# Expert stage of a mixture-of-experts layer: output scaled between the two gating operations, a third buffer of gated values, ScalarE's half of the weights copied behind its activations

## The chip, the cores and the metric

The kernel runs on one core of one Trainium2 chip. The metric is the device time of the whole program in microseconds (us), as the median of several executions. One execution was also recorded by the hardware profiler; every row below is from that one. A core has five engines with a queue of instructions each: TensorE (PE, its weight loads apart as PEld), VectorE (DVE), ScalarE (ACT), GpSimd (POOL) and SyncE (SP). They work in parallel, each in the order of its own program, and wait for each other on semaphores.

## The reference

The model is a small hybrid network over `x` of shape (4, 1024, 128), float32: attention, a mixture-of-experts feed-forward, a state-space layer, and the feed-forward again, each on a layer norm of `x` and added to it. The change touches only the two feed-forwards:

```python
logits = xf @ gate_w + gate_b
scores = jax.nn.softmax(logits.astype(jnp.float32), axis=-1)
top_vals, top_idx = jax.lax.top_k(scores, TOPK)          # TOPK = 2 of 16 experts
cw = (one_hot(top_idx, N_EXPERTS) * top_vals[..., None]).sum(axis=1)
h = jnp.einsum('td,edh->teh', xf, w1) + b1               # 128 -> 176
g = jnp.einsum('td,edh->teh', xf, w3) + b3
a = jax.nn.silu(h) * g
y = jnp.einsum('teh,ehd,te->td', a, w2, cw) + cw @ b2    # 176 -> 128
```

The 4096 tokens go to two experts each, so 8192 rows; sorted by expert and padded to tiles of 128 they make at most 80 tiles.

## The kernel before, in words

`hybrid_kernel` runs its phases one after another. Each feed-forward is `route_and_share` (which sorts token rows into a DRAM array `slots` by expert) and then `experts`, the stage that the change touches. In the trace its tiles carry the tag `f1e_` in the first feed-forward and `f2e_` in the second.

`experts` goes through N = 80 tiles of 128 rows. All engines run a loop over the tiles that is written out by hand, without a scheduler: the order of instructions on an engine is the order of the code. For one tile *i*, whose expert is known only at run time, the work is:

- SP loads the 128 rows (`xs`, a ring of 12).
- DVE and ACT each copy one half (186 columns) of the expert's first-layer weights and biases from the array of all experts to a fixed place, `w13`: the *left half* by DVE (L1529), the *right half* by ACT (L1490). Ahead of either stands a `value_load`, a load of the expert's number from memory into a register of that engine's sequencer (L1528, L1489); it shows as TENSOR_LOAD, FUSED_REGOPS and SEQ_ASSERT. `w13` is a ring of W_RING = 3.
- PE transposes the rows (L1457), ACT copies the transpose to `xsT` (L1500).
- PE makes three *hidden* products: L1467 (first 128 columns of the silu part), L1468 (its last 48 and the last 48 of the linear part), L1469 (first 128 of the linear part). Float32 matmuls show as two passes each.
- ACT applies Silu to the two pieces (L1510, L1511).
- DVE multiplies in the linear part: the *first gating operation* (L1543, 128 partitions) and the *second* (L1546, 48 partitions). They write `aT`, a pair of buffers; the second one raises semaphore `a`.
- PE makes the *output product* (L1478, two matmuls with two passes each, from `aT` and the expert's second-layer weights), after its own `value_load` (L1470).
- DVE *scales* the output by the routing weight (L1553) into `y`, and POOL scatters it to DRAM (L1440).

The order on each engine inside one step *i* of its loop before the change:

- PE: transpose of *i*, hidden products of *i*-1, output product of *i*-3 (waits for `a` of *i*-3 and for the scaling of *i*-4, as they share one bank of PSUM).
- ACT: right half of *i*+1, `xsT` of *i*, the two Silu of *i*-1.
- DVE: left half of *i*+2, the two gating operations of *i*, scaling of *i*-2.

A half of tile *m* may be copied when the gating of tile *m* - W_RING is done (`act.wait_ge(s["a"], i - W_RING + 1)`, L1488 and L1527), since the place is the same; the first gating operation of tile *i* may write its `aT` when the output product of tile *i*-2 has read it (L1540).

## Time and profile before

| | |
|---|---|
| median of 3 runs | 1409.42 us (1407.84 to 1410.43) |
| profiled execution | 1409.57 us |
| its span (first to last instruction) | 1407.9 us |
| PE matmul busy over the span | 1111.6 us (79%) |
| DVE busy | 922.1 us (65%) |
| ACT busy | 678.3 us (48%) |
| POOL busy | 450.9 us (32%) |
| expert stages, by the page's groups | two, of 80 tiles each |

Busy time is when the engine's own instructions ran; the shares are over a program with several quite different phases, so they say little of one phase. The two expert stages take about 190 us each, over a quarter of the span together. In slices of 35 us that lie wholly in the stages the page shows PE at 7 or 8 tenths, DVE at 5 and ACT at 4 or 5; no engine is at 9.

### The profile page before, as it was taken

Reading aid. Unit: us, or ns where it says so; the run is one execution under the profiler, and the core shown is the slowest. Engines: PE = TensorE matmul, PEld = TensorE weight load, DVE = VectorE, ACT = ScalarE, POOL = GpSimd, SP = SyncE. Lnnn points to the kernel's source line nnn. Section 1 sums busy time; section 2 is a strip of 40 time slices with the busy share of each in tenths; the row PEclk is TensorE's granted clock in tenths of the full one; section 3 lists DMA queues with packets and bytes.
Section 4 is the critical chain, followed back from the end, with each engine's and each line's share of the span. In section 5 each row is a group of like instructions: output and inputs, shape, how many; then the busy total and the mean of one; then the engine's idle time right before and its main releaser. Section 6 shows DMA issues by size and latency. Waiting matters only on the chain. (4 is left out here: it accounts for less than half of the span.)

```text
span 1407.9 us, 24821 instructions
## 1 busy us (share of the span) xinstructions
PE 1111.6 (79%) x7000; PEld 645.5 (46%) x7000; DVE 922.1 (65%) x2693; ACT 678.3 (48%) x1461; POOL 450.9 (32%) x558
## 2 busy tenths in 40 slices
PE   5755799999999999988798478785375984887881
PEld 3533334444444444434555366664234653666661
DVE  4896878888888888843667255554636673555552
ACT  5553056666666666665462245453302641454550
POOL 1244112212222122220177244443300574344444
PEclk9985589999999999999899799998567996999995
DMA  2014223322243222200013122221200122222216
GB/s 73 23 57 124 48 43 69 68 43 36 67 75 75 42 50 42 50 10 3 6 52 82 49 60 59 61 59 60 96 0 1 39 69 58 60 58 61 58 51 189
DMA packets 90992, 78.29 MB, mean 56 GB/s; under 512 B 24950, under 2 KB 76455, under 8 KB 90827
## 3 DMA queue, kind: packets, MB, share of 16 engines
q1 hardware_dynamic: 81386, 57.14, 17.7%
q0 software_dynamic: 9216, 19.02, 4.1%
q8 instruction: 62, 1.02, 0.3%
q10 hardware_dynamic: 256, 0.53, 0.2%
q14 instruction: 72, 0.58, 0.2%
HBM read 48.78 MB, written 30.59 MB: 56 GB/s over the span
## 5 line engine op out<-in xcount | busy, mean ns | idle before, releaser
L903 DVE TENSOR_REDUCE b_mx<-b_ps_sm 128x1 f32<-128x512 f32 (+3 forms) x768 | 380.2, 551 | 64.8 <-PE b_ps_sm L819 36.4
L782 ACT ACTIVATE b_probs<-b_ps_sm 128x1024 f32<-128x1024 f32 (+3 forms) x384 | 290.8, 808 | 197.7 <-PE b_ps_sm L857 197.1
L835 PE MATMUL b_ps_o<-b_probs,v 128*9 128x512 f32 (+3 forms) x1536 | 161.9, 494 | 0.5 <-POOL b_probs L763 0.3
L763 POOL TENSOR_SCALAR_AFFINE_SELECT b_probs<-b_probs 128x512 f32<-128x512 f32 x128 | 81.2, 634 | 203.0 <-ACT b_probs L782 203.0
L815 PE MATMUL b_ps_sm<-b_k_stack,b_q_stack 72*128 72x512 bf16 (+1 forms) x480 | 144.1, 341 | 1.2
L1440 POOL DMA_INDIRECT parted<-f2e_y,f2e_xs x80 | 76.6, 957 | 123.3 <-DVE f2e_y L1553 123.3
L1440 POOL DMA_INDIRECT parted<-f1e_y,f1e_xs x80 | 76.6, 957 | 121.1 <-DVE f1e_y L1553 121.1
L819 PE MATMUL b_ps_sm<-b_maskneg,b_ident_b 128*128 128x128 bf16 x512 | 115.0, 230 | 0.0
L857 PE MATMUL b_ps_sm<-b_q_stack,b_k_stack 75*128 75x512 bf16 (+1 forms) x480 | 110.5, 327 | 0.0
L1148 POOL DMA_INDIRECT slots<-f2rows,f2slot x64 | 63.2, 987 | 120.4 <-ACT f2rows L1232 101.2
L815 PE MATMUL b_ps_sm<-k_stack,q_stack 72*128 72x512 bf16 (+3 forms) x288 | 89.7, 362 | 11.1 <-POOL b_maskneg L737 10.1
L815 PEld LDWEIGHTS b_ps_sm<-b_k_stack,b_q_stack 72*128 72x128 bf16 x480 | 45.5, 100 | 107.9 <-DVE b_mx L903 70.1
L1478 PE MATMUL f2e_ps<-w,f2e_aT 128*128 x320 | 59.0, 309 | 35.4 <-DVE f2e_y L1553 35.4
L1148 POOL DMA_INDIRECT slots<-f1rows,f1slot x64 | 63.7, 995 | 70.0 <-ACT f1rows L1232 50.8
L1478 PE MATMUL f1e_ps<-w,f1e_aT 128*128 x320 | 57.4, 303 | 35.7 <-DVE f1e_y L1553 35.7
L1490 ACT COPY f2e_w<-w 128x186 f32 x80 | 27.7, 347 | 103.9 <-DVE f2e_aT L1546 86.6
L1490 ACT COPY f1e_w<-w 128x186 f32 x80 | 27.7, 347 | 103.9 <-DVE f1e_aT L1546 85.2
L857 PE MATMUL b_ps_sm<-q_stack,k_stack 75*128 75x512 bf16 (+3 forms) x288 | 68.5, 336 | 3.2 <-ACT b_probs L782 1.7
L748 POOL CAST b_max_parts<-b_top 128x32 bf16<-128x32 f32 x32 | 6.7, 209 | 196.4 <-DVE b_top L909 195.4
L1478 PEld LDWEIGHTS f2e_ps<-w,f2e_aT 128*128 128x128 f32 x320 | 43.9, 198 | 50.1 <-issue 50.1
L1478 PEld LDWEIGHTS f1e_ps<-w,f1e_aT 128*128 128x128 f32 x320 | 42.5, 192 | 50.3 <-issue 50.3
L819 PEld LDWEIGHTS b_ps_sm<-b_maskneg,b_ident_b 128*128 128x128 bf16 x512 | 52.4, 102 | 22.2 <-issue 3.8
(320 smaller groups left out, 2175.2 us busy)
## 6 DMA issues: line engine op xcount, KB each, us to landing
b_k_stack<-k_parts SPq DMA_DIRECT2D x30, 192.0 KB
b_q_stack<-q_parts SPq DMA_DIRECT2D x90, 64.0 KB
f1e_xs<-slots SPq DMA_DIRECT2D x80, 65.0 KB, 1.8
f2e_xs<-slots SPq DMA_DIRECT2D x80, 65.0 KB, 1.8
f1e_back<-parted SPq DMA_DIRECT2D x4, 1024.0 KB, 9.4
f2e_back<-parted SPq DMA_DIRECT2D x4, 1024.0 KB, 9.2
k_stack<-k_parts SPq DMA_DIRECT2D x18, 192.0 KB
q_stack<-q_parts SPq DMA_DIRECT2D x54, 64.0 KB
```

Source lines behind the costliest of these rows:

```text
L748: nc.gpsimd.tensor_copy(max_parts[:, part, :], left).then_inc(s["mx_chain"], 1)
L763: nc.gpsimd.affine_select(out=blk, in_=blk, compare_op=ALU.is_ge, fill=0.0, base=0, pattern=[[0, G], [1, P]], channel_multiplier=-1).then_ ...
L782: nc.scalar.activation(probs[:, i % 3, 2 * hp:2 * hp + 2, 0:w], ps_s[:, hp, :, 0:w], ACT.Exp, scale=SCALE).then_inc(s["exp"], 1)
L815: mm = nc.tensor.matmul(out, q_stack[r][0:KROWS, j, qt * P:(qt + 1) * P], k_stack[r][0:KROWS, j, c:c + keys], start=True, stop=not on_diag ...
L819: mm = nc.tensor.matmul(out[:, keys - P:keys], ident_b[:, :], maskneg[:, :], start=False, stop=True, skip_group_check=True)
L835: mm = nc.tensor.matmul(ps_o[32 * j:32 * j + HD + 1, lo - hf * HALFQ:HALFQ], keep.v[:, b * NT + kb, g * G + j, :], probs[:, i % 3, j, 0:w] ...
L857: mm = nc.tensor.matmul(ps_s[:, hp, jj, 0:w], k_stack[r][0:SROWS, j, kb * P:(kb + 1) * P], q_stack[r][0:SROWS, j, lo:lo + w], start=True, ...
L903: nc.vector.tensor_reduce(mx[:, u % 2, c // HALFQ, j * NT + qt:j * NT + qt + 1], ps_sm[:, bank_of[at], 0:keys], AX_X, ALU.max).then_inc(s[ ...
L1148: nc.gpsimd.indirect_dma_start(out=slots_dram, out_offset=bass.IndirectOffsetOnAxis(ap=keep.slot[:, k, t:t + 1], axis=0), in_=keep.rows[:, ...
L1440: nc.gpsimd.indirect_dma_start(out=parted_dram, out_offset=bass.IndirectOffsetOnAxis(ap=where, axis=0), in_=y[:, i % Y_RING, :], in_offset ...
L1478: mm = nc.tensor.matmul(ps[:, 1, 0:D], aT[:, j % 2, c, :], w2[:, bass.ds(e * (2 * D) + c * D, D)], start=(c == 0), stop=(c == 1))
L1490: nc.scalar.copy(w13[:, i % W_RING, W_CUT:WROW], stored[:, bass.ds(e * WROW + W_CUT, WROW - W_CUT)]).then_inc(s["w_right"], 1)
```

## The change

Four things are changed in `experts`, and only there:

1. `W_RING` is 4, so the place for a half of tile *m* comes free with the gating of tile *m*-4.
2. `aT` becomes a ring of A_RING = 3: the first gating operation of tile *i* waits for the output product of tile *i*-3.
3. On ACT the right half of *i*+1 now stands behind the two Silu of *i*-1. On DVE the scaling of *i*-2 now stands between the two gating operations of *i*, and the left half of *i*+2 at the end of the step.
4. Each of the three hidden products raises `h`, so the first Silu waits only for the first product, the second Silu for the second, and the first gating operation, which needs the third, waits for that itself.

```diff
-W_RING = 3
+W_RING = 4
+A_RING = 3
...
-    aT = sb("aT", [P, 2, 2, P])
+    aT = sb("aT", [P, A_RING, 2, P])
...
-                nc.tensor.matmul(h[:, 0, :], w[:, 0:P], xsT[:, j % 2, :], start=True, stop=True)
-                nc.tensor.matmul(h[0:LOW + FH, 2, :], w[:, 2 * P:HIDDEN], xsT[:, j % 2, :], start=True, stop=True)
+                nc.tensor.matmul(h[:, 0, :], w[:, 0:P], xsT[:, j % 2, :], start=True, stop=True).then_inc(s["h"], 1)
+                nc.tensor.matmul(h[0:LOW + FH, 2, :], w[:, 2 * P:HIDDEN], xsT[:, j % 2, :], start=True, stop=True).then_inc(s["h"], 1)
...
         for i in range(N + 1):
-            if i + 1 < N:
-                right_half(i + 1)
             if i < N:
                 act.wait_ge(s["xT_ps"], i + 1)
                 if i >= 2:
-                    act.wait_ge(s["h"], i - 1)
+                    act.wait_ge(s["h"], 3 * (i - 1))
...
-                act.wait_ge(s["h"], j + 1)
+                act.wait_ge(s["h"], 3 * j + 1)
...
                 nc.scalar.activation(sil[:, j % 2, 0, :], h[:, 0, :], ACT.Silu, bias=bias[:, 0:1]).then_inc(s["sil"], 1)
+                act.wait_ge(s["h"], 3 * j + 2)
                 nc.scalar.activation(sil[LOW:LOW + FH, j % 2, 1, :], h[0:FH, 2, :], ACT.Silu, bias=bias[0:FH, 2:3]).then_inc(s["sil"], 1)
+            if i + 1 < N:
+                right_half(i + 1)
...
         for i in range(N + 2):
-            if i + 2 < N:
-                left_half(i + 2)
...
             if i < N:
                 dve.wait_ge(s["w_right"], i + 1)
                 dve.wait_ge(s["sil"], 2 * i + 1)
-                if i >= 2:
-                    dve.wait_ge(s["y_ps"], i - 1)
-                v.scalar_tensor_tensor(out=aT[:, i % 2, 0, :], in0=h[:, 1, :], scalar=bias[:, 1:2],
+                dve.wait_ge(s["h"], 3 * i + 3)
+                if i >= A_RING:
+                    dve.wait_ge(s["y_ps"], i - A_RING + 1)
+                v.scalar_tensor_tensor(out=aT[:, i % A_RING, 0, :], in0=h[:, 1, :], scalar=bias[:, 1:2],
                                        in1=sil[:, i % 2, 0, :], op0=ALU.add, op1=ALU.mult)
-                dve.wait_ge(s["sil"], 2 * i + 2)
-                v.scalar_tensor_tensor(out=aT[low, i % 2, 1, :], in0=h[low, 2, :], scalar=bias[low, 3:4],
-                                       in1=sil[low, i % 2, 1, :], op0=ALU.add, op1=ALU.mult).then_inc(s["a"], 1)
             if 2 <= i:
                 j = i - 2
                 dve.wait_ge(s["y_ps"], j + 1)
...
                 v.tensor_scalar(y[:, j % Y_RING, :], ps[:, 1, 0:D], xs[:, j % XS_RING, D + 1:D + 2], None,
                                 ALU.mult).then_inc(s["y"], 1)
+            if i < N:
+                dve.wait_ge(s["sil"], 2 * i + 2)
+                v.scalar_tensor_tensor(out=aT[low, i % A_RING, 1, :], in0=h[low, 2, :], scalar=bias[low, 3:4],
+                                       in1=sil[low, i % 2, 1, :], op0=ALU.add, op1=ALU.mult).then_inc(s["a"], 1)
+            if i + 2 < N:
+                left_half(i + 2)
```

What this does to the order of instructions, first on DVE in the middle of the first expert stage, before. One step is seven rows; `f1e_w` is the ring `w13`, L1543 and L1546 are the gating operations, L1553 the scaling:

```order
L1528 TENSOR_LOAD f1expert
L1528 ISA x2
L1529 ISA
L1529 COPY f1e_w<-w 128x186
L1543 SCALAR_TENSOR_TENSOR f1e_aT<-f1e_ps,f1e_w,f1e_sil 128x128
L1546 SCALAR_TENSOR_TENSOR f1e_aT<-f1e_ps,f1e_w,f1e_sil 48x128
L1553 TENSOR_SCALAR f1e_y<-f1e_ps,f1e_xs 128x128
L1528 TENSOR_LOAD f1expert
```

The same place on DVE of the changed kernel, where the lines are L1530 and L1531 (left half), L1544 and L1555 (gating) and L1551 (scaling):

```order
L1530 TENSOR_LOAD f1expert
L1530 ISA x2
L1531 ISA
L1531 COPY f1e_w<-w 128x186
L1544 SCALAR_TENSOR_TENSOR f1e_aT<-f1e_ps,f1e_w,f1e_sil 128x128
L1551 TENSOR_SCALAR f1e_y<-f1e_ps,f1e_xs 128x128
L1555 SCALAR_TENSOR_TENSOR f1e_aT<-f1e_ps,f1e_w,f1e_sil 48x128
L1530 TENSOR_LOAD f1expert
```

The scaling has moved ahead of the second gating operation; the count of instructions is the same, and the register load now stands right behind the second gating operation.

On ACT in the same stretch, before, with the register load and copy of the right half at L1489 and L1490, `xsT` at L1500 and Silu at L1510 and L1511:

```order
L1489 TENSOR_LOAD f1expert
L1489 ISA x2
L1490 ISA
L1490 COPY f1e_w<-w 128x186
L1500 COPY f1e_xsT<-f1e_ps 128x128
L1510 ACTIVATE f1e_sil<-f1e_ps,f1e_w 128x128
L1511 ACTIVATE f1e_sil<-f1e_ps,f1e_w 48x128
L1489 TENSOR_LOAD f1expert
```

And of the changed kernel, with the same four as L1490 and L1491, L1499, L1509 and L1511:

```order
L1490 TENSOR_LOAD f1expert
L1490 ISA x2
L1491 ISA
L1491 COPY f1e_w<-w 128x186
L1499 COPY f1e_xsT<-f1e_ps 128x128
L1509 ACTIVATE f1e_sil<-f1e_ps,f1e_w 128x128
L1511 ACTIVATE f1e_sil<-f1e_ps,f1e_w 48x128
L1490 TENSOR_LOAD f1expert
```

In the steady loop the rows of ACT follow one another as before; "behind the activations" moves only the place at which the loop begins, so in the middle of the stage the edit on ACT is in what each row waits for, and its order differs only in the first steps.

## Rows read from the trace of the kernel before

**Rows 1.** Scaling and gating lines: count, ns min/median/max, first and last start
```profile
L1553 DVE TENSOR_SCALAR f1e_y<-f1e_ps,f1e_xs x80: 350/351/352, 800.4 to 978.3; 128x128 f32<-128x128 f32 x80
L1553 DVE TENSOR_SCALAR f2e_y<-f2e_ps,f2e_xs x80: 350/351/352, 1200.3 to 1380.4; 128x128 f32<-128x128 f32 x80
```

**Rows 2.** Busy time in stretches: PE, PEld, DVE, ACT, POOL, PEclk, DMA share, GB/s
```profile
790.00:979.00 189.00, 148.59 (x880) 114.86 (x880) 105.32 (x320) 93.19 (x320) 75.68 (x80) 0.97 0.21 57
1189.00:1381.00 192.00, 150.13 (x880) 116.85 (x880) 105.58 (x321) 92.08 (x320) 75.63 (x79) 0.95 0.21 56
```

**Rows 3.** Chain of waits, one step late in the second stage: start us, us, what
```profile
1356.14 0.28 ACTq L1489
...
1356.77 0.04 ACT f2e_w L1490
...
1357.02 0.26 ACT f2e_xsT L1500
1357.28 0.28 ACT f2e_sil L1510
...
1357.64 0.35 DVE f2e_aT L1543
1358.00 0.37 DVE f2e_aT L1546
1358.39 0.28 ACTq L1489
```

**Rows 4.** Timeline of DVE, one step of the first stage: start us, us, instruction
```profile
883.98 0.35 DVE L1543 SCALAR_TENSOR_TENSOR f1e_aT<-f1e_ps,f1e_w,f1e_sil 128x128 f32<-128x128 f32 x1 [0.63 <-ACT f1e_sil L1510]
884.34 0.36 DVE L1546 SCALAR_TENSOR_TENSOR f1e_aT<-f1e_ps,f1e_w,f1e_sil 48x128 f32<-48x128 f32 x1
884.73 0.35 DVE L1553 TENSOR_SCALAR f1e_y<-f1e_ps,f1e_xs 128x128 f32<-128x128 f32 x1
885.46 0.26 DVE L1529 COPY f1e_w<-w 128x186 f32 x1 [0.38 <-issue]
886.23 0.35 DVE L1543 SCALAR_TENSOR_TENSOR f1e_aT<-f1e_ps,f1e_w,f1e_sil 128x128 f32<-128x128 f32 x1 [0.51 <-ACT f1e_sil L1510]
```

**Rows 5.** Timeline of PE, the same step
```profile
883.76 0.30 PE L1457 MATMUL f1e_ps<-ident,f1e_xs 128*128 128x128 f32 x1
884.00 0.46 PE L1467 MATMUL f1e_ps<-f1e_xsT,f1e_w 128*128 128x128 f32 x2
...
884.52 0.39 PE L1469 MATMUL f1e_ps<-f1e_xsT,f1e_w 128*128 128x128 f32 x2
885.33 0.71 PE L1478 MATMUL f1e_ps<-w,f1e_aT 128*128 x4 [0.42 <-DVE f1e_y L1553]
886.02 0.30 PE L1457 MATMUL f1e_ps<-ident,f1e_xs 128*128 128x128 f32 x1
```

**Rows 6.** Register load of PE's sequencer in that step, as in Rows 1
```profile
L1470 PEldq TENSOR_LOAD <-f1expert x1: 308/308/308, 884.0 to 884.0; - x1
...
L1470 PEldq SEQ_ASSERT  x1: 18/18/18, 884.6 to 884.6; - x1
```

**Rows 7.** Chain of waits near the stage's end
```profile
1372.27 0.36 DVE f2e_y L1553
1372.63 0.24 issue
1372.87 0.72 PE f2e_ps L1478 x4
```

**Rows 8.** PE at the first stage's start: timeline, then that stretch as in Rows 2
```profile
794.25 0.64 PE L1467 MATMUL f1e_ps<-f1e_xsT,f1e_w 128*128 128x128 f32 x2
794.68 0.64 PE L1468 MATMUL f1e_ps<-f1e_xsT,f1e_w 128*112 128x128 f32 x2
...
794.00:800.00 6.00, 4.94 (x24) 4.62 (x23) 2.28 (x7) 3.01 (x10) 0.00 (x0) 0.50 0.29 64
```

**Rows 9.** Timeline of POOL where its scatters stand in a queue, routing stage
```profile
1146.50 0.95 POOL L1148 DMA_INDIRECT slots<-f2rows,f2slot  x1 [0.30 <-issue]
1147.76 0.96 POOL L1148 DMA_INDIRECT slots<-f2rows,f2slot  x1 [0.30 <-issue]
```

**Rows 10.** What SP's queue waited for: us in total, times, longest us
```profile
SPq L1421 <- DMA parted<-f1e_y,f1e_xs: 79.7, 60, 3.1
```

**Rows 11.** A second-stage stretch with a slower step, as in Rows 2
```profile
1225.00:1232.00 7.00, 5.74 (x30) 5.00 (x31) 3.69 (x11) 2.93 (x11) 2.27 (x4) 0.76 0.22 60
```

**Rows 12.** Timeline of DVE in that stretch
```profile
1226.04 0.35 DVE L1553 TENSOR_SCALAR f2e_y<-f2e_ps,f2e_xs 128x128 f32<-128x128 f32 x1
...
1228.69 0.35 DVE L1553 TENSOR_SCALAR f2e_y<-f2e_ps,f2e_xs 128x128 f32<-128x128 f32 x1
```

More of the change, by code:

```diff
@@ L1477, in _ @@
                 for c in range(2):
-                    mm = nc.tensor.matmul(ps[:, 1, 0:D], aT[:, j % 2, c, :], w2[:, bass.ds(e * (2 * D) + c * D, D)],
+                    mm = nc.tensor.matmul(ps[:, 1, 0:D], aT[:, j % A_RING, c, :], w2[:, bass.ds(e * (2 * D) + c * D, D)],
                                           start=(c == 0), stop=(c == 1))
@@ L1502, in _ @@
                 j = i - 1
-                act.wait_ge(s["h"], j + 1)
+                act.wait_ge(s["h"], 3 * j + 1)
+                act.wait_ge(s["w_left"], j + 1)
+                act.wait_ge(s["w_right"], j + 1)
                 if j >= 2:
@@ L1506, in _ @@
                 bias = w13[:, j % W_RING, HIDDEN:WROW]
-                act.wait_ge(s["w_left"], j + 1)
-                act.wait_ge(s["w_right"], j + 1)
                 h = ps[:, 2 + 3 * (j % 2):5 + 3 * (j % 2), 0:P]
                 nc.scalar.activation(sil[:, j % 2, 0, :], h[:, 0, :], ACT.Silu, bias=bias[:, 0:1]).then_inc(s["sil"], 1)
+                act.wait_ge(s["h"], 3 * j + 2)
                 nc.scalar.activation(sil[LOW:LOW + FH, j % 2, 1, :], h[0:FH, 2, :], ACT.Silu, bias=bias[0:FH, 2:3]).then_inc(s["sil"], 1)
+            if i + 1 < N:
+                right_half(i + 1)
         if out is None:
@@ L1533, in _ @@
         for i in range(N + 2):
-            if i + 2 < N:
-                left_half(i + 2)
+            bias = w13[:, i % W_RING, HIDDEN:WROW]
+            h = ps[:, 2 + 3 * (i % 2):5 + 3 * (i % 2), 0:P]
             if i < N:
@@ L1538, in _ @@
                 dve.wait_ge(s["sil"], 2 * i + 1)
-                if i >= 2:
-                    dve.wait_ge(s["y_ps"], i - 1)
-                bias = w13[:, i % W_RING, HIDDEN:WROW]
-                h = ps[:, 2 + 3 * (i % 2):5 + 3 * (i % 2), 0:P]
-                v.scalar_tensor_tensor(out=aT[:, i % 2, 0, :], in0=h[:, 1, :], scalar=bias[:, 1:2],
+                dve.wait_ge(s["h"], 3 * i + 3)
+                if i >= A_RING:
+                    dve.wait_ge(s["y_ps"], i - A_RING + 1)
+                v.scalar_tensor_tensor(out=aT[:, i % A_RING, 0, :], in0=h[:, 1, :], scalar=bias[:, 1:2],
                                        in1=sil[:, i % 2, 0, :], op0=ALU.add, op1=ALU.mult)
-                dve.wait_ge(s["sil"], 2 * i + 2)
-                v.scalar_tensor_tensor(out=aT[low, i % 2, 1, :], in0=h[low, 2, :], scalar=bias[low, 3:4],
-                                       in1=sil[low, i % 2, 1, :], op0=ALU.add, op1=ALU.mult).then_inc(s["a"], 1)
             if 2 <= i:
```

## The prediction

> **What bounds the kernel now.** The change touches only the two expert stages, so I read those. First how often a tile leaves: the first and last scaling of a stage. In the first it is 800.4 and 978.3, in the second 1200.3 and 1380.4 [rows 1], with 79 intervals between: 2.252 and 2.280 us per tile. Then the busy time of each engine over a stage [rows 2]: per tile (divided by 80) PE 148.59/80 = 1.86, PEld 114.86/80 = 1.44, DVE 105.32/80 = 1.32, ACT 93.19/80 = 1.16, POOL 75.68/80 = 0.95 us. None reaches 2.25, so a chain over several engines sets the pace. Its links stand in the chain of waits [rows 3]: ACT's register load for the right half at 1356.14, the copy at 1356.77, `xsT` at 1357.02, Silu at 1357.28 by the chain, the gating operations at 1357.64 and 1358.00, and at 1358.39 the same register load again: 2.25 us, exactly one tile. The load waits for semaphore `a` of the gating just ended. In words: the copy of the right half of *i*+1 waits for the gating of *i*-2, and behind it on ACT stands the Silu of *i*-1, on which the next gating waits. A ring of 3 and in-order execution make one loop with one tile in it.
>
> A second loop lies close behind. On PE the step is transpose 883.76, hidden products 884.00, third product to 884.91, output product from 885.33, next transpose 886.02 [rows 5]. The hole of 0.42 ahead of the output product is put down to the scaling, which ended at 884.73 + 0.35 = 885.08 [rows 4]; 0.24 to 0.25 us from the end of a scaling to the output product is the usual distance [rows 7]. Before, the first gating operation waits for the output product two tiles back, so: gating 0.36, gating 0.39, scaling 0.35, 0.24, output product 0.72 [rows 3, 4, 7], about 0.05 more to DVE: 2.11. A change to the right half's copy alone would have bought only 2.25 - 2.11.
>
> **The change part by part.**
>
> *W_RING 4, right half behind the activations.* In steady state ACT's order is the same; only the wait moves from the gating of *i*-2 to that of *i*-3, a tile earlier, already past. The 2.25 loop is cut. ACT alone then needs its busy 1.16 plus the register load (1356.14 to the copy 1356.77, 0.63) less the 0.36 of the second Silu that runs meanwhile: 1.43. It is not the bound. The left half waits the same tile earlier and was not waiting.
>
> *aT ring of 3.* The first gating operation waits for an output product one step earlier; the 2.11 loop is cut. No instruction is added.
>
> *Scaling between the gating operations.* It is issued 0.36 earlier in a step, relative to the gating. PE waits for it, so this is what could close PE's hole. But the scaling of *i*-2 needs the output product of *i*-2, which on PE follows the hidden products of *i*, and now the second gating operation and the left half's copy are queued behind that wait; for the second gating wait the hidden products of *i*+2 (their PSUM) and the output product of *i*. The loops with this wait: output product 0.71, 0.05, scaling 0.35, 0.24 = 1.35 for one tile. And through the second gating operation: output product 0.71, 0.05, scaling 0.39, gating 0.36, 0.1, hidden products up to the output product, then the output product two tiles on: about 2.9 for two tiles, 1.45 each. Neither binds.
>
> *h raised three times.* The first Silu may start behind the first product rather than the third, up to 884.52 + 0.39 - 884.46 = 0.45 earlier [rows 5]. This shortens the latency of a tile; it sets no pace once the loops are cut, so I count it at nothing by itself; what hides it is the DVE loop below. The extra wait (`h`) on the first gating operation costs DVE's sequencer some hundredths, done while the left half's copy (0.26) runs: from 0 to 0.10, I take 0.05.
>
> What is late next? Two engines on their own.
>
> - DVE: starts in one step [rows 4]: gating to next 0.36, next to next 0.39, last to left half's copy 0.73 (it runs 0.35, then the 0.38 idle is the rest of the register load that began with it), copy 0.26, and 0.05 as above: 1.79 us. The order of the three does not change this sum, as the load overlaps whichever is last, 0.35 or 0.36 long.
> - PE: transpose 0.24, hidden products 0.91 (884.00 to 884.91), output product to the next transpose 0.69, without the hole 1.84. But the rows overlap when packed: the pace inside is the weight load's, and of the third product's 0.39 only the first 0.2 need pass before the next begins. Its register load starts at 884.0 and its last part is at 884.6 [rows 6]; 0.25 more to the matmul, 884.86, so a hole of some 0.1 to the packed place stays. I bound PE by 1.44 (PEld busy) and 1.86 (PE busy) [rows 2], and take 1.75.
>
> The Trainium skill, in "Perfetto Trace Analysis" (Identifying the Most-Contended Engine), says of TensorE that the busy share of matmul rows is no good measure of how near its limit it is, since pipelined instructions look different in the trace, and that the busy time of the weight loads is a better one. By the first measure the stage could not go under 1.86, by the second under 1.44 for PE, and then DVE's 1.79 is what is left. The packing of the passes above is in favour of the second.
>
> POOL in a queue needs 1.26 per scatter [rows 9]; SP waited 79.7 us of the 178 of a stage for scatters to land [rows 10], so it needs about (178 - 79.7)/68 = 1.45 at most for each of the 68 refills. Both stay below.
>
> So the pace is max(DVE 1.79, PE 1.75). The two are close, each has now and then a late register load (a tenth of a us and up), and there is no slack left to swallow that; I add 0.04: **1.83 us per tile**.
>
> *Tiles that do not gain as much.* The last 4 intervals drain the pipeline. In the second stage some steps run while PE is at its lower clock: the granted clock of 1225 to 1232 is 0.76 [rows 11], a mix of 2.4 and 1.2 GHz, and the interval there is 1228.69 - 1226.04 = 2.65 [rows 12]. At 1.2 GHz (clock 0.50) PE starts two passes each 0.43 [rows 8], and a step has 11 passes: 11 x 0.215 = 2.37. I count 10 such tiles, each gaining 2.65 - 2.40 = 0.25. The start of a stage is set by first transposes, copies and hidden products at 1.2 GHz and gains nothing that I can name.
>
> *Sum.* First stage 75 x (2.255 - 1.83) = 31.9; second 65 x 0.425 + 10 x 0.25 = 30.1; together 62. Late loads that now fall on the path instead of beside it cost perhaps 0.35 on one tile in 15: 160/15 x 0.35 = 3.7. Net 58. From the profiled execution's 1409.57 (0.15 above the median, which makes no difference) that gives **1351 us**.
>
> **The rivals.**
>
> *A, the pace falls on a mixed wait near 2.03.* The scaling now waits in the middle of DVE's step. If the first gating ends at 0.36 but the output product only some 0.24 later, and DVE cannot absorb it because it has only 0.04 of slack against PE, the step is 1.79 + 0.24 = 2.03. For it: DVE and PE have nearly the same bound. Against: the wait and the loop of DVE do not add in a steady loop, for a late scaling only moves the next copy and gating into idle time. 0.225 x 150 = 34 off: 1376.
>
> *B, PE's hole is its register load, not the scaling.* Then PE keeps 1.84 + 0.42 = 2.26 and nothing is gained: 1409. Against: the load's last part is at 884.6 and the product starts at 885.33, 0.24 behind the scaling's end. It would also be the case that the change does not do what it says.
>
> *C, slower: the lower clock.* If PE were granted 1.2 GHz through the stages, the pace would be the 2.37 of eleven passes plus some 0.03, 2.40 against 2.255: 158 x 0.145 = 23 more, 1432. With 0.425 gained on a fast tile and 0.145 lost on a slow one it decides above 0.425/(0.425 + 0.145) = 75% of tiles at the lower clock. Against: the granted clock is 0.97 and 0.95 over the stages [rows 2], and the changed PE has shorter holes, not longer. The Trainium skill in "TensorE: Matmul & The Clock Gate" (HAM oscillation) ties the fall of the clock to idle gaps of PE; by that rule this rival gets less likely, which the trace supports so far as the low clock stands at the stage's start.
>
> *D, better: no bound but the loads.* PE near 1.6 and DVE, if the second gating operation and the load overlap better, 1.72: 150 x 0.53 = 79, less the 4, 75 off: 1334.
>
> **How the numbers follow.** Forecast (pace 1.77 to 1.95) 0.68, A 0.17, B 0.03, C 0.03, D 0.07, and 0.02 for a small gain under 0.2%. The forecast's own range: 150 x (2.255 - 1.95) = 46 to 150 x 0.485 = 73 off, less or more the 4 for loads: 1337 to 1366. To leave out no more than 2 in 10 I reach to D's edge and into A: 1335 to 1379. A measurement of this kernel tells about 0.2% (2.8 us) from no change. Faster by more than that 0.94, within 0.03, slower 0.03.
>
> **What would show it.** Right: in the changed trace the first and last scaling of a stage lie 145 to 152 us apart instead of 178 and 180; ACT's copy of the right half no longer waits for the second gating operation; DVE has almost no wait for Silu, its idle time is mostly the 0.38 of the register load; DVE busy share near 72% (1.32/1.83) within the stages; the hole ahead of the output product under 0.2; granted clock at 0.95 or more. Wrong if: DVE is seen waiting for the output product ahead of the scaling more than a tenth of a us per tile while PE waits too (A); the output product follows PE's register load at a pace of 2.2 (B); the clock in rows like [rows 2] falls under 0.8 (C). Step by step, the weakest terms are PE's 1.75, which the trace before shows only with its hole, and the 0.05 for the added wait.

## The result and the profile after

The changed kernel takes 1270.68 us (median of 4 executions, 1269.11 to 1271.81) against 1409.93 us before: a ratio of 0.9013, 95% interval 0.8998 to 0.9029. I had forecast 1351 us with a range of 1335 to 1379. The sign was right, but the gain is 139 us where 58 were forecast, and the time lies far outside the range.

Nearly the whole gain is in the two expert stages. These are the scaling's rows of the changed kernel (count, ns min/median/max, first and last start), to be set against [rows 1]:

```profile
L1551 DVE TENSOR_SCALAR f1e_y<-f1e_ps,f1e_xs x80: 343/351/353, 798.7 to 910.4; 128x128 f32<-128x128 f32 x80
L1551 DVE TENSOR_SCALAR f2e_y<-f2e_ps,f2e_xs x80: 341/350/353, 1129.4 to 1241.4; 128x128 f32<-128x128 f32 x80
```

The 79 intervals take 111.7 and 112.0 us, 1.414 and 1.418 per tile, where they took 177.9 and 180.1. That is 66.2 + 68.1 = 134.3 us; 1.7 us more came before the first scaling, and 3.0 between the two stages, from the last scaling of the first to the first of the second. The forecast pace (the time from one tile to the next) was 1.83. The second stage gained as much per tile as the first: the slower steps of [rows 11], which I had left with a small gain, are not there any more, and the granted clock is 1.00 in every stretch from 1130 to 1241.

Busy time in a steady stretch of the first stage (columns: PE, PEld, DVE, ACT, POOL, then granted PE clock, DMA share, GB/s):

```profile
800.00:900.00 100.00, 99.89 (x779) 91.62 (x778) 91.12 (x283) 84.69 (x284) 67.47 (x72) 1.00 0.36 97
```

Beside [rows 2] every engine is fuller; PE's rows leave almost no gap, its weight loads are busy 92% and DVE 91%. The granted clock is 1.00, the level of 2.4 GHz. The waits of the first stage from 800 to 910 (total us, times, longest), first before:

```profile
ACT f1e_w L1490 <- DVE f1e_aT L1546: 53.3, 48, 1.7
...
DVE f1e_w L1529 <- issue: 18.9, 48, 0.7
```

and in the changed kernel:

```profile
ACT f1e_w L1491 <- issue: 10.3, 45, 0.5
PEld f1e_ps L1479 <- issue: 4.2, 16, 0.9
...
DVE f1e_y L1551 <- PE f1e_ps L1479: 0.8, 2, 0.6
DVE f1e_w L1531 <- issue: 0.7, 2, 0.4
```

ACT's copy no longer waits for the gating, as forecast. The last line is the one that matters for what was missed. DVE's idle time of 0.38 us per tile ahead of the left half's copy, which [rows 4] show as "issue" and which I carried over as a fixed cost, is gone: 0.7 us in two places, where the kernel before had 18.9 us in 48. One step of DVE in the timeline (start us, us, instruction) shows it directly:

```profile
860.99 0.35 DVE L1551 TENSOR_SCALAR f1e_y<-f1e_ps,f1e_xs 128x128 f32<-128x128 f32 x1
861.37 0.36 DVE L1555 SCALAR_TENSOR_TENSOR f1e_aT<-f1e_ps,f1e_w,f1e_sil 48x128 f32<-48x128 f32 x1
861.75 0.26 DVE L1531 COPY f1e_w<-w 128x186 f32 x1
862.05 0.35 DVE L1544 SCALAR_TENSOR_TENSOR f1e_aT<-f1e_ps,f1e_w,f1e_sil 128x128 f32<-128x128 f32 x1
```

From the second gating operation to the copy it is 0.38 us, not 0.73. The register load has not become shorter. It starts earlier. Its row in the sequencer of DVE ("DVEq"), in the step of [rows 4] before and in the step above:

```profile
L1528 DVEq TENSOR_LOAD <-f1expert x1: 305/305/305, 884.7 to 884.7; - x1
```

```profile
L1530 DVEq TENSOR_LOAD <-f1expert x1: 315/315/315, 861.0 to 861.0; - x1
```

Before, the load began when the second gating operation ended (884.34 + 0.36 = 884.70). Now it begins at 861.0, while the second gating operation ahead of it on the same engine begins only at 861.37. The same on PE, whose load now starts at 860.7, before the transpose and the hidden products that stand ahead of it in the program:

```profile
860.24 0.71 PE L1479 MATMUL f1e_ps<-w,f1e_aT 128*128 x4
860.78 0.27 PE L1458 MATMUL f1e_ps<-ident,f1e_xs 128*128 128x128 f32 x1
860.89 0.39 PE L1468 MATMUL f1e_ps<-f1e_xsT,f1e_w 128*128 128x128 f32 x2
861.12 0.38 PE L1469 MATMUL f1e_ps<-f1e_xsT,f1e_w 128*112 128x128 f32 x2
861.33 0.39 PE L1470 MATMUL f1e_ps<-f1e_xsT,f1e_w 128*128 128x128 f32 x2
861.60 0.71 PE L1479 MATMUL f1e_ps<-w,f1e_aT 128*128 x4
862.14 0.27 PE L1458 MATMUL f1e_ps<-ident,f1e_xs 128*128 128x128 f32 x1
```

```profile
L1471 PEldq TENSOR_LOAD <-f1expert x1: 304/304/304, 860.7 to 860.7; - x1
```

Transpose to hidden products is 0.11 (it was 0.24 in [rows 5]), output product to the next transpose 0.54 (0.69), hidden products to the output product 0.71 (1.33 with the hole): 1.36 us for this step; the mean is 1.414.

The Trainium skill, "Perfetto Trace Analysis" (Identifying the Most-Contended Engine), which I weighed in the prediction, is borne out in its direction: the busy time of PE's matmul rows, 1.86 us per tile, was no lower limit of the pace, since the pace is now 1.41. The busy time of the weight loads, 1.44 per tile in [rows 2], came nearer, but it was no lower limit either: in the changed kernel the same loads are busy 0.916 x 1.414 = 1.30 us per tile.

### The profile page after: what moved, and what is told of

Its sections match the earlier page's. It is cut to its first block and busy times, and to the rows that moved or that the text cites. A ratio compares the mean times of both kernels' runs of the same rounds, so it can differ in the third digit from the quotient of the medians.

```text
span 1269.0 us, 24975 instructions
## 1 busy us (share of the span) xinstructions
PE 1041.4 (82%) x7000; PEld 624.4 (49%) x7000; DVE 918.6 (72%) x2693; ACT 688.1 (54%) x1461; POOL 451.8 (36%) x558
## 5 line engine op out<-in xcount | busy, mean ns | idle before, releaser
L815 PE MATMUL b_ps_sm<-k_stack,q_stack 72*128 72x512 bf16 (+3 forms) x288 | 89.7, 361 | 11.1 <-POOL b_maskneg L737 10.1
L815 PEld LDWEIGHTS b_ps_sm<-k_stack,q_stack 72*128 72x128 bf16 x288 | 28.2, 103 | 73.4 <-DVE b_mx L903 42.7
L857 PEld LDWEIGHTS b_ps_sm<-b_q_stack,b_k_stack 75*128 75x128 bf16 x480 | 40.3, 98 | 25.0 <-ACT b_probs L782 3.4
L221 POOL TENSOR_TENSOR a_parts<-a_xnT,a_parts 128x512 bf16<-128x512 f32 x16 | 21.1, 1317 | 86.1 <-ACT a_parts L349 85.5
L942 ACT ACTIVATE std<-mv,eps 128x8 f32<-128x8 f32 x12 | 3.4, 300 | 85.0 <-DVE mv L936 85.0
```

The lines of the kernel that those rows point to most:

```text
L221: nc.gpsimd.tensor_tensor(parts[:, n, j % 2, 2, :], r, parts[:, n, j % 2, 1, :], ALU.subtract).then_inc(done, 1)
L815: mm = nc.tensor.matmul(out, q_stack[r][0:KROWS, j, qt * P:(qt + 1) * P], k_stack[r][0:KROWS, j, c:c + keys], start=True, stop=not on_diag ...
L857: mm = nc.tensor.matmul(ps_s[:, hp, jj, 0:w], k_stack[r][0:SROWS, j, kb * P:(kb + 1) * P], q_stack[r][0:SROWS, j, lo:lo + w], start=True, ...
```

## The experiments

The kernel before took 1408.6 to 1409.9 us (medians) beside these runs. "Pace" is the first stage's, from the first and last start of the scaling divided by 79. Those that start from the changed kernel are compared with its 1270.68 us; since the kernel before varied by 1.4 us from one set to the next, a difference of a us or two between two kernels says nothing. The two stages together have 158 intervals, hence the factor in the sums.

| kernel | us | ratio to before, 95% | pace |
|---|---|---|---|
| changed | 1270.68 | 0.8998 to 0.9029 | 1.414 |
| changed, load after the scaling | 1328.06 | 0.9417 to 0.9449 | 1.784 |
| changed, load after the gating | 1369.76 | 0.9705 to 0.9737 | 2.039 |
| changed, W_RING 3 | 1271.22 | 0.9010 to 0.9040 | 1.415 |
| changed, A_RING 2 | 1316.85 | 0.9331 to 0.9362 | 1.709 |
| changed, scaling last | 1291.02 | 0.9154 to 0.9192 | 1.543 |
| changed, `h` waited for whole | 1276.76 | 0.9050 to 0.9084 | 1.449 |
| before, W_RING 4 | 1396.70 | 0.9900 to 0.9941 | 2.200 |
| before, A_RING 3 | 1405.04 | 0.9965 to 0.9987 | 2.241 |
| before, both rings | 1310.36 | 0.9286 to 0.9317 | 1.658 |
| the same, left half's wait late | 1313.84 | 0.9307 to 0.9338 | 1.678 |

### Does the start of the register load make the difference?

One wait, for the scaling of the same step, is added to DVE's loop, so that the load can begin only with the second gating operation, as the prediction had taken for granted:

```diff
             if i + 2 < N:
+                if i >= 2:
+                    dve.wait_ge(s["y"], i - 1)
                 left_half(i + 2)
```

> The changed kernel with one wait more: DVE's register load for the left half waits until the scaling of the same step is done, so it can begin only together with the second gating operation, as my prediction assumed it would by itself. Theory 1 (the load ran early, behind the scaling's start, because its own semaphore had long been raised, and the 0.38 us of idle time that I carried over from the trace before was a wait for that semaphore): one DVE step is 0.33 + 0.38 + 0.70 + 0.29 = 1.70 to the 1.79 of the prediction, against 1.41 in the changed kernel; 158 x 0.29 to 0.38 = 46 to 60 us more than the changed kernel, 1317 to 1331 us. Rival (the load's start does not matter, PE alone sets the pace at 1.41): 1271 to 1275 us.

1328.06 us, 57 more than the changed kernel. Its DVE timeline, and the two scatters of POOL that fall into it:

```profile
860.71 0.26 DVE L1531 COPY f1e_w<-w 128x186 f32 x1 [0.37 <-issue]
861.00 0.35 DVE L1544 SCALAR_TENSOR_TENSOR f1e_aT<-f1e_ps,f1e_w,f1e_sil 128x128 f32<-128x128 f32 x1
861.26 0.34 DVE L1551 TENSOR_SCALAR f1e_y<-f1e_ps,f1e_xs 128x128 f32<-128x128 f32 x1
861.64 0.36 DVE L1555 SCALAR_TENSOR_TENSOR f1e_aT<-f1e_ps,f1e_w,f1e_sil 48x128 f32<-48x128 f32 x1
862.41 0.49 DVE L1531 COPY f1e_w<-w 128x186 f32 x1 [0.41 <-issue]
862.93 0.35 DVE L1544 SCALAR_TENSOR_TENSOR f1e_aT<-f1e_ps,f1e_w,f1e_sil 128x128 f32<-128x128 f32 x1
```

```profile
860.22 0.96 POOL L1441 DMA_INDIRECT parted<-f1e_y,f1e_xs  x1 [0.98 <-DVE f1e_y L1551]
861.88 0.96 POOL L1441 DMA_INDIRECT parted<-f1e_y,f1e_xs  x1 [0.70 <-DVE f1e_y L1551]
```

The idle time with the word "issue" is back, 22.1 us in 55 steps from 800 to 900, and DVE waits there for almost nothing else (0.3 us). So the start of the load makes the difference, and the changed kernel does not hold it back. The pace is 1.784, and my sum for this arrangement was 1.79; but that agreement is luck. The steps alternate. From the scaling ahead of the shown copy of 0.26 to the next scaling it is 1.66 us (859.60 to 861.26), and the step with the copy of 0.49 takes 1.94 (861.26 to 863.20). The sum had neither: it has a copy of 0.26, 0.05 for the added wait, and wider distances between the operations.

Nearly every second copy is long, and the rows say when. In the first stage of this run all 35 long copies (0.42 to 0.51 us) begin 0.51 to 0.59 us after a scatter of POOL has begun and end 1.01 or 1.02 us after it; all 41 copies that begin up to 0.50 us or at least 0.84 us after one take 0.26. In the changed kernel, where a copy begins 0.14 to 0.47 us after a scatter, none is long. That the scatter is the cause rests on these times; no run moves it, and what the two would share is not shown. The longer copies are worth (0.363 - 0.26) x 158 = 16 us by the mean of the first stage, an estimate, so that about 41 of the 57 us are the held-back load itself.

Holding it one instruction longer:

```diff
             if i + 2 < N:
+                dve.wait_ge(s["a"], i + 1)
                 left_half(i + 2)
```

> The changed kernel with a later tie than in the run tied to the scaling: DVE's register load for the left half now waits for the second gating operation of the same step. Theory 1 (each shift of the load's start goes onto the pace in full): 0.33 + 0.38 + 0.36 + 0.03 + 0.70 + 0.29 = 2.09 us per tile, 158 x 0.68 = 107 us more than the changed kernel, 1378 us. Rival (the load costs its 0.37 us of idle time once, wherever it is tied): 1328 us as in that run.

1369.76 us, pace 2.039. The rival is out; the 2.09 is missed by 0.05, mostly because the sum puts 0.33 between the first gating operation and the scaling, and they lie 0.27 apart here:

```profile
861.10 0.26 DVE L1531 COPY f1e_w<-w 128x186 f32 x1 [0.76 <-issue]
861.39 0.35 DVE L1544 SCALAR_TENSOR_TENSOR f1e_aT<-f1e_ps,f1e_w,f1e_sil 128x128 f32<-128x128 f32 x1
861.66 0.34 DVE L1551 TENSOR_SCALAR f1e_y<-f1e_ps,f1e_xs 128x128 f32<-128x128 f32 x1
```

The idle time is now 0.76 us and labelled "issue", although the load waits for a semaphore: it starts at 860.4, when the second gating operation ends (859.99 + 0.36 = 860.35). From 800 to 900 the same wait stands under "issue" in 33 steps (25.5 us) and under the gating operation, L1555, in 15 (11.4 us). So the word "issue" can cover a wait for a semaphore when it is the register load that waits.

And was this the wait in the kernel before? There with both rings enlarged, the left half's wait is set back to the gating that it waited for with three buffers:

```diff
-            if i >= W_RING:
-                dve.wait_ge(s["a"], i - W_RING + 1)
+            if i >= W_RING - 1:
+                dve.wait_ge(s["a"], i - W_RING + 2)
```

> The kernel before with both rings enlarged (1310 us), but with the wait of the left half kept as it was with three buffers, on the gating operation that ended just ahead of the scaling. Theory 1 (that wait, not the issue of the instruction ahead, started the load in the trace before): DVE's step is 0.36 + 0.39 + 0.73 + 0.29 = 1.77 us, over the 1.66 of both rings: 158 x 0.11 = 17 us more, 1327 us. Rival (my prediction: the left half was not waiting for anything): 1310 us, no change.

1313.84 us, 3.5 more than with both rings, near the rival's time. Yet the rows show the mechanism. In 800 to 900 of this run the waits have

```profile
DVE f1e_w L1530 <- issue: 23.4, 59, 0.7
```

and the load stands at

```profile
L1529 DVEq TENSOR_LOAD <-f1expert x1: 300/300/300, 860.6 to 860.6; - x1
```

while the same two views of the kernel with both rings and the early wait are

```profile
DVE f1e_w L1530 <- issue: 4.3, 15, 0.4
```

```profile
L1529 DVEq TENSOR_LOAD <-f1expert x1: 304/304/304, 861.3 to 861.3; - x1
```

With the late wait the load begins at the end of the second gating operation (860.25 + 0.36 = 860.61); with the early one at 861.3, 0.2 us before that operation ends (861.16 + 0.36 = 861.52). The two kernels differ in nothing but this wait, so the wait makes the 0.38 of idle time, as theory 1 says. But little was to be lost by it, since DVE's step with the held-back load just fits the pace that the other loop sets. I had summed the step to 1.77 and it takes 1.66, from the scaling at 860.64 to the next at 862.30:

```profile
860.64 0.35 DVE L1554 TENSOR_SCALAR f1e_y<-f1e_ps,f1e_xs 128x128 f32<-128x128 f32 x1
861.36 0.26 DVE L1530 COPY f1e_w<-w 128x186 f32 x1 [0.38 <-issue]
861.55 0.35 DVE L1544 SCALAR_TENSOR_TENSOR f1e_aT<-f1e_ps,f1e_w,f1e_sil 128x128 f32<-128x128 f32 x1
861.91 0.36 DVE L1547 SCALAR_TENSOR_TENSOR f1e_aT<-f1e_ps,f1e_w,f1e_sil 48x128 f32<-48x128 f32 x1
```

The first gating operation starts 0.19 after the copy, before the copy's end, not 0.29.

### What do the rings give?

```diff
-W_RING = 4
+W_RING = 3
```

on the changed kernel:

> The changed kernel with W_RING back at 3. Theory 1 (what counts is how many tiles lie between the copy of a half and the gating that it waits for; moving the copies behind the work of the step already took one tile off the lead, so with a ring of 3 the right half waits for the gating one step back, not for the one just done): the loop right half, xsT, Silu, gating has two tiles in it, (2.25 + 0.38)/2 = 1.31 us, under the 1.41, so the time stays at 1271 us, at most 1280. Rival (the fourth buffer is what opened the loop): the 2.25 loop is back and the time is near 1400 us.

1271.22 us, no difference that can be measured. The fourth buffer is not needed where the copies stand at the end of the step. With that order the copy that follows the Silu of *i*-1 is the one of *i*+1, where before it was the one of *i*+2, so the lead is a tile shorter and a ring of 3 suffices. So the edit on ACT does change the steady loop, although its rows follow one another as before: what changes is the tile that the copy is for. The same holds for the left half on DVE.

```diff
-A_RING = 3
+A_RING = 2
```

on the changed kernel:

> The changed kernel with A_RING at 2. Theory 1: the first gating operation waits again for the output product two tiles back, and the loop output product 0.71, 0.05, gating 0.35, scaling 0.35, 0.24 = 1.70 us sets the pace: 158 x 0.29 = 46 us more, 1317 us. Rival (the third buffer only gives slack that nothing uses): 1271 us.

1316.85 us, pace 1.709, as theory 1 had it: in the changed kernel the third buffer of gated values is worth 46 us.

The kernel before with W_RING = 4 alone:

```diff
-W_RING = 3
+W_RING = 4
```

> The kernel before with W_RING 4 alone. Theory 1: the 2.25 loop is cut and the aT loop of 2.11 (gating 0.37, 0.39, scaling 0.35, 0.25, output product 0.71, 0.05) is next: 158 x 0.14 = 22 us less, 1387 us. Rival: the copy's wait is the only one that matters and the time falls to that of both rings, 1310 us.

1396.70 us, 12 less, which is under 1% but well clear of the spread. The direction is right; the loop through `aT` is 2.20, not 2.11. DVE and PE of this run in one step:

```profile
860.61 0.35 DVE L1553 TENSOR_SCALAR f1e_y<-f1e_ps,f1e_xs 128x128 f32<-128x128 f32 x1
...
862.05 0.35 DVE L1543 SCALAR_TENSOR_TENSOR f1e_aT<-f1e_ps,f1e_w,f1e_sil 128x128 f32<-128x128 f32 x1 [0.93 <-PE f1e_ps L1478]
```

```profile
861.21 0.71 PE L1478 MATMUL f1e_ps<-w,f1e_aT 128*128 x4 [0.71 <-DVE f1e_y L1553]
```

Output product start to gating start is 862.05 - 861.21 = 0.84, where I had 0.71 + 0.05. The other three links (0.36, 0.39, 0.60) are as summed: 2.19. The kernel before with A_RING = 3 alone:

```diff
+A_RING = 3
...
-    aT = sb("aT", [P, 2, 2, P])
+    aT = sb("aT", [P, A_RING, 2, P])
...
-                if i >= 2:
-                    dve.wait_ge(s["y_ps"], i - 1)
+                if i >= A_RING:
+                    dve.wait_ge(s["y_ps"], i - A_RING + 1)
```

> The kernel before with A_RING 3 alone. Theory 1: the 2.25 loop through the right half's register load is untouched and the 2.11 loop lies under it: 1409 us, no change. Rival (the two loops share the pace): 10 to 20 us less.

1405.04 us in 10 executions, 0.13% to 0.35% less than before: close to theory 1 but not nothing. The pace went from 2.252 to 2.241 and from 2.280 to 2.237, so the second stage gained most. The trace of the kernel before shows where: in its second stage the first gating operation waited for the output product in 3 steps,

```profile
DVE f2e_aT L1543 <- PE f2e_ps L1478: 3.2, 3, 1.1
```

in its first stage in 2 (2.2 us), and with A_RING = 3 it did so in none and one (0.5 us). Both rings together, nothing moved:

> The kernel before with both rings enlarged (W_RING 4, A_RING 3) and nothing moved. Theory 1: the 2.25 and 2.11 loops are cut; what is left is the loop over two tiles through all three hidden products 0.77, 0.05, Silu 0.46, both gating operations 0.72, scaling 0.35, 0.24, output product 0.71, transpose 0.13 = 3.43, 1.72 us per tile: 1410 - 158 x 0.54 = 1325 us. So the rings alone give 85 of the 139 us. Rival (the order of the instructions is what opened the loops): over 1380 us. Rival 2 (the rings do it all): 1271 to 1280 us.

1310.36 us, 98 less than before: more than the two single gains of 12 and 4 by far. Each ring alone only uncovers the loop of the other. The pace of 1.658 (1.72 expected) is the loop over two tiles; ACT and DVE have their waits in it, at the third hidden product and at Silu:

```profile
862.03 0.37 ACT L1511 ACTIVATE f1e_sil<-f1e_ps,f1e_w 128x128 f32<-128x128 f32 x1 [0.40 <-PE f1e_ps L1470]
```

```profile
862.49 0.35 DVE L1544 SCALAR_TENSOR_TENSOR f1e_aT<-f1e_ps,f1e_w,f1e_sil 128x128 f32<-128x128 f32 x1 [0.24 <-ACT f1e_sil L1511]
...
863.24 0.35 DVE L1554 TENSOR_SCALAR f1e_y<-f1e_ps,f1e_xs 128x128 f32<-128x128 f32 x1
```

The scaling is followed by the output product at 863.84, and the loop began with the hidden products at 861.16: 2.68 us. From an output product to the next hidden products it is 0.65 (862.14 to 862.79 in this run). Together that is 3.33 us for two tiles, 1.66 each.

### What do the order on DVE and the split of `h` give?

The second gating operation of *i* goes back ahead of the scaling of *i*-2:

```diff
+            if i < N:
+                dve.wait_ge(s["sil"], 2 * i + 2)
+                v.scalar_tensor_tensor(out=aT[low, i % A_RING, 1, :], ...
             if 2 <= i:
                 j = i - 2
...
-            if i < N:
-                dve.wait_ge(s["sil"], 2 * i + 2)
-                v.scalar_tensor_tensor(out=aT[low, i % A_RING, 1, :], ...
             if i + 2 < N:
                 left_half(i + 2)
```

> The changed kernel with the scaling behind the second gating operation again. Theory 1: the loop over two tiles (transpose to hidden products 0.11, first gating 0.89 after the first hidden product's start, gating 0.37, gating 0.39, scaling to output product 0.60, output product to transpose 0.54) is 2.90, 1.45 us per tile, just above the 1.41 of the changed kernel: 158 x 0.04 = 6 us more, 1277 us. Rival (the place of the scaling is what closed PE's hole, as I predicted): a hole of 0.36 ahead of each output product comes back, 1271 + 57 = 1328 us.

1291.02 us, 20 more, between the two. Theory 1 left a loop out. In this run the register load starts at 861.3 and the scaling, which stands ahead of it, at 861.42; what had ended just before is PE's output product, for which the scaling waits:

```profile
860.57 0.71 PE L1479 MATMUL f1e_ps<-w,f1e_aT 128*128 x4
...
862.02 0.71 PE L1479 MATMUL f1e_ps<-w,f1e_aT 128*128 x4
```

860.57 + 0.71 = 861.28, and 0.04 later the load begins. So here too the load follows the last semaphore wait ahead of it in the program. Then (DVE, same run) copy at 862.05, gating 862.26 and 862.62, and the scaling and output product after them: output product's end 0.05, load to copy 0.73, 0.21, 0.36, 0.39, 0.60, output product 0.71 is 3.05 for two tiles, 1.52. Measured 1.543. From 800 to 900 the copy stands idle under "issue" in 37 steps, 11.1 us in all. With the scaling in the middle the second gating operation is out of this loop. The loop is read from the rows of one step and its sum; no run moves the load alone with the scaling last.

```diff
-                act.wait_ge(s["h"], 3 * j + 1)
+                act.wait_ge(s["h"], 3 * j + 3)
```

so that both Silu wait for all three products:

> The changed kernel in which both Silu wait for all three hidden products, as before. Theory 1: the first gating now comes 1.33 after the first hidden product's start, and the loop over two tiles is 0.11 + 1.33 + 0.35 + 0.60 + 0.54 = 2.93, 1.465 us per tile: 158 x 0.055 = 9 us more, 1280 us. Rival (my prediction's term, worth nothing): 1271 us.

1276.76 us, pace 1.449 against 1.465 expected: 6 us for the split. Undoing the order of the scaling costs 20 and the split 6; without either (and with the lead of before) it is 40. So the 139 us can be told as steps: W_RING 4 takes 1409.9 to 1396.7, A_RING 3 on top of it to 1310.4, and what else was changed (the place of the scaling and of the copies, and the split of `h`) to 1270.7. In another sequence the shares would be others, as the loops cover one another.

### What sets the pace now?

| kernel | us | ratio to before, 95% | pace |
|---|---|---|---|
| changed, no register load on PE | 1256.01 | 0.8903 to 0.8933 | 1.328 |
| changed, narrow left half | 1268.85 | 0.8994 to 0.9024 | 1.410 |
| both | 1250.92 | 0.8864 to 0.8898 | 1.290 |
| no register load on PE, DVE, ACT | 1256.19 | 0.8909 to 0.8939 | 1.320 |

```diff
-                which[j] = nc.tensor.value_load(keep.expert[0:1, j:j + 1], min_val=0, max_val=E - 1)
+                which[j] = 0
...
-                    mm = nc.tensor.matmul(ps[:, 1, 0:D], aT[:, j % A_RING, c, :], w2[:, bass.ds(e * (2 * D) + c * D, D)],
+                    mm = nc.tensor.matmul(ps[:, 1, 0:D], aT[:, j % A_RING, c, :], w2[:, c * D:(c + 1) * D],
```

> The changed kernel without PE's register load: the output product always takes the second-layer weights of expert 0, with fixed addresses (this part of the computation is left out, so its time is read only for the pace). Asks what sets the 1.41 us now. Theory 1 (PE and DVE are both full: PE's sequencer needs 1.36 to 1.39 per step, DVE's instructions 1.36): with PE relieved to about 1.30, DVE holds the pace at 1.36 to 1.39, so 4 to 8 us less: 1263 to 1267 us. Rival (PE alone sets it): 158 x 0.11 = 17 us less, 1254 us. Rival 2 (DVE alone): 1271 us.

1256.01 us, 15 less: the rival's size. PE with its register load, not DVE, holds most of the pace of 1.41. PE's rows without the load:

```profile
861.22 0.39 PE L1470 MATMUL f1e_ps<-f1e_xsT,f1e_w 128*128 128x128 f32 x2
861.44 0.65 PE L1479 MATMUL f1e_ps<-w,f1e_aT 128*128 128x128 f32 x4
```

Third hidden product to output product is 0.22 here, the packed distance, and was 0.27 in the changed kernel; output product to transpose is 0.49 (861.44 to 861.93) and was 0.54. DVE's step, which I had taken as full at 1.36, went down to 1.32 with it (its copies start at 860.36 and 861.68), as the scaling starts 0.26 to 0.27 after the first gating operation there (860.65 and 860.92) instead of 0.30 to 0.34 (860.65 and 860.99 in the changed kernel).

```diff
-W_CUT = WROW // 2
+W_CUT = WROW // 4
```

> The changed kernel with the cut between the halves moved: DVE copies 93 columns instead of 186, ACT 279. DVE's copy falls by about 0.1 us, ACT's grows by about 0.08 (ACT has some 0.2 us of idle time per step). Theory 1 (both full): PE holds the pace at about 1.39, 0 to 4 us less, 1267 to 1271 us. Rival (DVE alone sets it): 158 x 0.1 = 16 us less, 1255 us. Rival 2 (ACT becomes the bound): slower than 1271 us.

1268.85 us; its interval overlaps that of the changed kernel, so I call no difference. The copy of 93 columns takes 0.21 us (in the next run), not the 0.16 that I had counted on.

> Both at once: no register load on PE (expert 0 for the output product) and DVE's copy at 93 columns. Theory 1 (both engines full): now both are relieved and the pace falls to that of POOL's scatters in a queue, 1.26, or of packed PE, about 1.30: 158 x 0.11 to 0.15 = 17 to 24 us less, 1247 to 1254 us. Rival (one engine alone): no more than the better of the two single edits.

1250.92 us, 5 less than without PE's load alone: with PE relieved the width of DVE's copy does count, so DVE is next behind PE's register load. The busy times of 800 to 890 (columns as above):

```profile
800.00:890.00 90.00, 89.91 (x769) 89.06 (x769) 82.23 (x280) 85.25 (x280) 66.39 (x71) 1.00 0.38 105
```

PE's weight loads are at 99%.

Without any register load, the copies too take expert 0 from a fixed place:

```diff
-            e = v.value_load(keep.expert[0:1, i:i + 1], min_val=0, max_val=E - 1)
+            e = 0
...
-            e = nc.scalar.value_load(keep.expert[0:1, i:i + 1], min_val=0, max_val=E - 1)
+            e = 0
...
```

> The changed kernel without any register load per tile on PE, DVE and ACT (all weights of the experts are taken from expert 0, with fixed addresses; the widths are as in the changed kernel). Theory 1 (in the changed kernel the loads of DVE and ACT are hidden, and DVE is full with its own instructions, 0.33 + 0.38 + 0.36 + 0.28 = 1.35): the same as without PE's load alone, 1263 to 1267 us. Rival (the loads on DVE and ACT still cost): well below that, 1255 us or less.

1256.19 us, the same as without PE's load alone. The register loads of DVE and ACT are hidden whole at a pace of 1.33, and so in the changed kernel too. The three kernels without PE's load take expert 0 for every output product, so they are no versions to use; none of the others beats the changed kernel by a measurable amount.

## Why the prediction was wrong, point by point

The kind of bound was read rightly and the two loops were cut, as forecast. What failed is the size of both bounds that were to come next, DVE's 1.79 and PE's 1.75. Either of them alone would have kept the forecast near where it was, for the pace was taken as the larger of the two.

- *The loop that bounds (2.25 us, through ACT's copy of the right half).* Right, and it is the loop which must be cut: W_RING or the new place of the copy does it. But "ACT's order is the same; only the wait moves ... a tile earlier" miscounted: the order also takes a tile off the lead, and the fourth buffer gives nothing there (1271.22 with three).
- *"The left half waits the same tile earlier and was not waiting."* **Failed.** Its register load waited for the gating operation just ended, exactly as on ACT. The 0.38 of idle time in [rows 4] stood under "issue", because the instruction that waited was one of the sequencer, and I read it as the rest of a load that began with the scaling. In that trace the end of the gating (884.70) and the start of the scaling (884.73) lie too close to tell the two apart; the pair of runs with both rings does.
- *The DVE bound, 1.79 us.* **The first term that failed.** Its 0.73 from the last of the three operations to the copy came from that held-back load. Free of the wait, the load starts up to 0.37 us ahead of the instruction before it, and the step is 0.34 + 0.38 + 0.38 + 0.30 = 1.40. "The order of the three does not change this sum" failed with it: with the scaling last it is 20 us more. The 1.784 with the load tied to the scaling meets the 1.79 by luck, as shown there: its steps are 1.66 and 1.94, and with both rings and the late wait, where no copy is long, the same held-back load gives 1.66. No run shows the 0.05 for the added wait on `h` as a cost.
- *The PE bound, 1.75 us.* **The second.** 1.36 in a clean step and 1.41 on average. I left the load standing between the hidden products and the output product, and took 0.24 and 0.69 as PE's own. The 0.69 contained a wait: ACT's copy to `xsT` ran from 885.61 to 885.87 in the trace before, and the next transpose, which waits for it, started at 886.02; now it is 0.54. Why the 0.24 is 0.11 now, the rows do not say. With DVE's 1.40 and this 1.75 in the sum the forecast would have come out some 6 us lower, still around 1345.
- *The tiles that were to gain less, the late loads, the 0.04.* Failed, and they explain why even the kernel with the load tied to the scaling, 1328.06 us, lies below the forecast. That kernel gained 37.0 us in the first stage and 40.0 in the second; the forecast had 31.9 and 30.1, took 3.7 off for late loads, and counted nothing outside the stages, where the profiled execution was 6.4 us shorter. In the changed kernel the second stage has the pace of the first (1.418 and 1.414).
- *The 2.11 loop through `aT`.* Right in kind, 2.20 in size. It is worth more than its place under the other suggests: 46 us when undone in the changed kernel.
- *h raised three times, worth nothing.* Nearly: 6 us alone, as the loop through all three products lies just above the new pace.
- *The scaling in the middle closes PE's hole.* The hole closed; undoing costs 20 us, by the rows by way of the load behind it.
- *Rivals.* A expected a wait of the scaling on the output product; in 800 to 910 it is 0.8 us in all. B and C did not occur; the granted clock was 0.95 over the stages' whole stretch and 1.00 in the steady part. D ("PE near 1.6 and DVE ... 1.72") had the right side and far too little of it, with a chance of 0.07.
- *Signs.* Of the signs that were to show it right, ACT's copy without its wait, DVE's near lack of a wait for Silu and the closed hole came; the stages of 145 to 152 us (112), DVE's busy share near 72% (91%) and the 0.38 as DVE's main idle time did not.
- *Range.* Both engine bounds were carried as single values with hundredths of play. From [rows 2] the busy times alone give DVE 1.32 and PEld 1.44, so "gain up to 2.255 - 1.44" stood there: 150 x 0.81 = 122 us off, 1288. The range should have reached there at least, and even that would not have held 1270.68, since the 1.44 was itself too long. (The 1366 at the upper end of the forecast's own range is a slip too: 46 us off, less the 4, is 1368.)

## What to carry to other kernels

An idle time labelled "issue" ahead of an instruction with a register load is no fixed cost: look whether the load itself carries a semaphore wait, and when that semaphore was raised. When several loops of waits have nearly the same length, edit them together and price each alone only in the version where the others are cut: here 12 and 4 us alone made 98 together. And for the outer bound of a pace, when its loops are cut, start from the engines' busy time per step, not from the distances between starts in the old trace, since these still hold waits. Even the busy time is no hard floor: DVE's 1.32 held, but PE's weight loads went from 1.44 to 1.30 per tile when they stood closer together.

## What the runs showed of the hardware that I had not expected

- A register load of DVE's sequencer began at 861.0, 0.37 us before the instruction that stands ahead of it on the engine (861.37). In the run with the scaling last it began 0.04 us after the end of the output product for which the instruction ahead waited. With both rings, where the two kernels differ only in the wait ahead of it, it began 0.2 us before the second gating operation's end (861.3 and 861.52) or right at it (860.6 and 860.61). In the steps looked at it follows the last wait in the program, not the last instruction's start; that this holds in general was not tested.
- PE's passes of 128 columns in float32 started 0.11 us apart at the full clock in a packed step (0.22 for two), eleven of them in 1.36 us with PE's register load and 1.34 without it in the steps looked at; the mean paces are 1.414 and 1.328, so the load's cost lies mostly in some steps: ahead of the output product PEld stood idle in 16 places, 4.2 us in all, from 800 to 910 with it.
- DVE operations that follow one another started 0.27 us apart although each took 0.34 to 0.35 (tied to the gating: 861.39 and 861.66).
- DVE's copy of 128x186 took 0.42 to 0.51 us instead of 0.26 whenever it began 0.51 to 0.59 us after the start of one of POOL's scatters (35 copies of the first stage, load tied to the scaling), and ended 1.01 or 1.02 us after that start. The cause is not shown.
